# Row maxima of two PSUM banks in one VectorE instruction, with one buffer of two banks in place of two of one

## The chip, the cores and the metric

The kernel runs on one core of one Trainium2 chip. Its engines work side by side, each through its own queue in order: TensorE (PE) multiplies matrices and writes only to PSUM, eight banks of 512 float32 a partition; VectorE (DVE) and ScalarE (ACT) read PSUM; GpSimd (POOL) works beside them; SyncE (SP) issues most DMAs. They meet at semaphores. The metric is device microseconds of one execution, the median of several.

## The reference

A graph step (edge messages, segment sum, GRU-like gates, batch norm) and after it a transformer layer over 1250 nodes of width 512: layer norms, a routed "spatial" attention without a mask, a routed "temporal" attention with a causal mask, a cross attention from the one to the other without a mask, and an MLP. The part that matters here:

```python
H = 8; HD = 64                       # D = 512
q = q.reshape(B, T, H, HD) * HD ** (-0.5)
att = jax.nn.softmax(jnp.einsum('bthd,bshd->bhts', q, k), axis=-1)
o = jnp.einsum('bhts,bshd->bthd', att, v).reshape(B, T, D)
```

with B = 1 and T = S = 1250. The softmax needs, for each of 1250 queries of each head, the maximum over 1250 keys.

## The kernel before

Numbers are carried as pairs of float16 (a high and a low part). The three attentions stand in the list `ATT` as "s" (spatial), "t" (temporal, causal) and "c" (cross). Queries and keys are cut into ten tiles of 125 nodes; keys also into the chunks `CH` of 500, 500 and 250.

A head has two kinds of score products. The first, coarse one serves the row maxima only: TensorE multiplies a tile of 125 queries with a chunk of keys (`maxima`, L986), and VectorE reduces it over the keys (`maxima`, L1825) into `mxs`. When all are there, VectorE reduces the chunks to one maximum a query (L1831), TensorE transposes the 10 columns (`turn`, L1062), and VectorE writes them into the operands as a shift (`shifts`, L1837). The second product gives the shifted scores, keys on the partitions (`scores`, L1018); ScalarE takes the exponential (L1371 to L1380), VectorE or GpSimd makes the low part (`prob_low`, L1817, or L727 and L729), and TensorE multiplies with the values (`weigh`, L1046, 12 small matmuls).

The order is written out by hand and the same on each engine. A head is a loop over its units of scores; a spatial or cross head has 25. I call one turn of that loop a slot. In slot u TensorE issues the scores of unit u + 4, then the next head's maxima that the list `early` gives to this slot, then weighs unit u, and now and then turns finished output rows (L1070). VectorE in slot u normalises what is due (L1849, L1854), makes the low part of unit u + 1 if the list `by` says "dve", reduces the maxima of the slot, and makes the low part of an output (L1863) where due. The maxima of the very first head of an attention stand between the value tiles (L1111) and key tiles (L958) instead (`first`).

`maximum_units` cuts the maxima. Without a mask there are 25 groups a head: 20 of one query tile with 500 keys, and 5 of two query tiles with the last 250 keys each. `early` spreads them over slots 2 to 18, one or two a slot. Group n goes to one of the two banks `M_BANKS` = (5, 6) in turn, so before filling a bank TensorE waits on `a_mx` for reduction n - 2 (the semaphore starts at 2), and VectorE waits on `a_mm` for group n. With a mask there are 18 groups of one tile and up to 500 keys.

The scores use the ring `S_BANKS` of four banks in the order of use, the values' products `O_BANKS`. In `by` the middle slots, from the first to the last with maxima, follow the period wide, dve, wide, low; the others dve, wide, dve. "wide" means one exponential on ScalarE and two passes on GpSimd, "low" two exponentials and one pass on GpSimd, "dve" two exponentials and one pass on VectorE.

Of the kernel before, what the change touches and what calls it, by code (L numbers as in the profile page):

```python
# [36 lines left out]
AX = mybir.AxisListType  # L37
# [5 lines left out]
P = 125  # L43
NT = N // P
# [8 lines left out]
CH = [(0, 500), (500, 500), (1000, 250)]  # L53
# [27 lines left out]
def program(nc, a, out):  # L81

    ctx = ExitStack()
    with ctx:
# [247 lines left out]
        def f_split(name):  # L332
            return LOWS[name][1] + NC
# [63 lines left out]
        def maximum_units(causal):  # L397


            if causal:  # L400
                return [[(t, k0, min(w, (t + 1) * P - k0), 0, (t + 1) * P - k0 <= w)]
                        for t in range(NT) for k0, w in CH if k0 < (t + 1) * P]
            return ([[(t, k0, w, 0, False)] for t in range(NT) for k0, w in CH[0:2]]
                    + [[(t + r, CH[2][0], PB, r * PB, False) for r in range(2)] for t in range(0, NT, 2)])

# [32 lines left out]
        WORD_MIN, WORD_MAX = (BASE * 16 + 1) * WORD, ((NG * NT + BASE) * 16 + NT) * WORD + N  # L438
        S_BANKS, M_BANKS, O_BANKS = (7, 0, 1, 2), (5, 6), (3, 4)
        NS = len(S_BANKS)  # L440
# [309 lines left out]
        def _(pe):  # L750
# [219 lines left out]
            def attention(a, x, source):  # L970
# [3 lines left out]
                def maxima(h, par, e):  # L974

                    k_both, _, q_high, _ = operands(x, par)
                    n = x["a0"] + h * nm + e
                    b = bank[M_BANKS[(x["a0"] + h * nm + e) % 2]]
                    pe.wait_ge(a_mx, n - 2 + 1 + 2)
                    todo = []  # L980
                    for t, k0, w, at, diagonal in x["maxima"][e]:
                        todo.append((b[0:P, at:at + w], q_high[:, t * P:(t + 1) * P], k_both[:, k0:k0 + w]))
                        if diagonal:
                            todo.append((b[0:P, at + w - P:at + w], gain16[0:P, 0:P], mask_t))
                    for m, (o, l, r) in enumerate(todo):
                        mm = pe.matmul(o, l, r, start=(m == 0), stop=(m == len(todo) - 1), skip_group_check=True)  # L986
                    mm.then_inc(a_mm, 1)
# [72 lines left out]
                def turn(h, par):  # L1060
                    pe.wait_ge(m_all, x["h0"] + h + 1)
                    pe.transpose(bank[M_BANKS[0]][0:NT, 0:P], mx[:, par, :], ident[0:P, 0:P]).then_inc(m_t, 1)  # L1062

# [151 lines left out]
        def _(act):  # L1215
# [144 lines left out]
            def exponentials(x):  # L1360
                nu = len(x["units"])

                def exps(hd, u):
# [3 lines left out]
                    b = score_bank("unit", n)  # L1367
                    act.wait_ge(s_sc, n + 1)
                    if BY[n] == "wide":
                        act.wait_ge(p_low, RANK[n] + 1)  # L1370
# [119 lines left out]
        def _(dve):  # L1490
# [318 lines left out]
            def attention(x, a):  # L1809
# [10 lines left out]
                def maxima(h, par, e):  # L1820
                    pieces = x["maxima"][e]
                    t, k0, w, _, _ = pieces[0]
                    b = bank[M_BANKS[(x["a0"] + h * nm + e) % 2]]
                    dve.wait_ge(a_mm, x["a0"] + h * nm + e + 1)
                    dve.tensor_reduce(mxs[:, par, t:t + len(pieces), k0 // 500],  # L1825
                                      b[0:P, 0:len(pieces) * w].rearrange("p (a n) -> p a n", a=len(pieces)), AX.X,
                                      ALU.max).then_inc(a_mx, 1)
# [5 lines left out]
                def shifts(h, par, half):  # L1833
# [4 lines left out]
                        out=operands(x, par)[3][HD:HD + NT, :].rearrange("p (a b) -> p a b", a=NT)[:, t, :],  # L1838
                        in0=bank[M_BANKS[0]][0:NT, 0:P].unsqueeze(1).to_broadcast([NT, NT // 2, P]), scalar=-QK_SCALE,
                        in1=blockdiag[:, t, :], op0=ALU.mult, op1=ALU.mult).then_inc(m_sh, 1)  # L1840
# [252 lines left out]
```

## Time and profile before

| | us |
|---|---|
| median of three executions | 1929.25 (1926.37 to 1933.16) |
| the profiled execution | 1934.8 |
| its span, first to last instruction | 1932.9 |
| TensorE busy (matmuls) | 1708.9 (88%) |
| VectorE busy | 1114.8 (58%) |
| ScalarE busy | 823.9 (43%) |
| GpSimd busy | 1005.0 (52%) |
| row maxima on VectorE, L1825 | 544 instructions, 328.7 |
| row maxima on TensorE, L986 | 704 matmuls |
| mean granted TensorE clock | 0.959 of full |

The page's shares are means over stages with different limits: graph step to about 650 us, spatial attention from about 720 to 1005 us, temporal from about 1105 to 1320 us, cross from about 1370 to 1670 us, MLP to the end. Matmuls overlap and their ends are modelled, so the time of one is read from the difference between the starts of neighbours.

### The profile page before, as it was taken

What the parts mean: (1) busy time and instruction counts of PE and PEld (TensorE: products, weight loads), DVE (VectorE), ACT (ScalarE), POOL (GpSimd) and SP (SyncE); (2) the same over time, 40 slices, a digit from 0 to 9 for tenths busy, and PEclk for the clock granted to TensorE, in tenths of its full rate; (3) what the DMA queues carried; (4) which work ended last, traced back from release to release, by engine and by line L of the source; (5) the groups of instructions that cost most, each with busy time, mean ns of one, the idle gap of its engine ahead of it and who ended that gap; (6) DMA issues with size and microseconds to landing.
All of it is one profiled execution on the core that took longest, in us unless ns stands there. A gap on an engine that the chain in (4) does not pass through costs nothing.

```text
span 1932.9 us, 42796 instructions
## 1 busy us (share of the span) xinstructions
PE 1708.9 (88%) x14784; PEld 1130.2 (58%) x14784; DVE 1114.8 (58%) x1839; ACT 823.9 (43%) x1472; POOL 1005.0 (52%) x1071
## 2 busy tenths in 40 slices
PE   3699999989995889999989988888789999989998
PEld 2366666635553645666665556665457666644565
DVE  6556666540028646788863357774568888677200
ACT  2233333332111633666664435554156676554300
POOL 5666666551300150888876007775238888587000
PEclk9899999989997599999999999999899999999999
DMA  4466666610000340221302003232212122231000
GB/s 115 138 172 177 174 177 174 158 50 22 22 0 9 132 132 8 54 52 32 71 19 81 20 22 65 57 80 105 73 34 49 35 55 50 81 89 44 1 26 26
DMA packets 79615, 139.27 MB, mean 72 GB/s; under 512 B 31191, under 2 KB 37113, under 8 KB 78694
## 3 DMA queue, kind: packets, MB, share of 16 engines
q1 hardware_dynamic: 40810, 76.66, 15.6%
q0 software_dynamic: 35840, 41.15, 8.0%
q10 hardware_dynamic: 2800, 19.20, 2.6%
q8 instruction: 111, 1.82, 0.4%
q14 instruction: 54, 0.44, 0.1%
HBM read 93.16 MB, written 12.80 MB: 55 GB/s over the span
## 4 chain that ended last, share of the span: by engine, by line
PE 70%; DVE 15%; DMA 5%; issue 4%; ACT 2%; SPq 2%; POOL 1%; DVEq 0%; ACTq 0%; POOLq 0%
PE twin L764 14%; PE twin L1018 8%; DVE mxs L1825 6%; PE twin L1046 6%; PE twin L842 5%; PE twin L792 5%; PE twin L986 5%; PE twin L865 5%; PE twin L848 4%; PE twin L958 3%; PE twin L1111 3%; PE twin L912 3%; DMA pages<-pages 3%; DVE pages L1817 2%; SPq L556 2%
## 5 line engine op out<-in xcount | busy, mean ns | idle before, releaser
L1825 DVE TENSOR_REDUCE mxs<-twin 125x1 f32<-125x500 f32 (+2 forms) x544 | 328.7, 640 | 94.8 <-PE twin L986 94.0
L1018 PE MATMUL twin<-pages 128*125 128x500 f16 (+7 forms) x1312 | 317.4, 340 | 41.8 <-DVE pages L1817 35.5
L764 PE MATMUL twin<-pages,slots 128*128 128x500 f16 (+1 forms) x1728 | 318.3, 347 | 21.9 <-POOL slots L688 6.9
L729 POOL TENSOR_TENSOR pages<-scratch,pages 125x500 f16<-125x500 f32 (+1 forms) x237 | 265.2, 1126 | 17.9 <-ACT pages L1376 3.4
L764 PEld LDWEIGHTS twin<-pages,slots 128*128 x1728 | 171.1, 99 | 168.9 <-issue 39.2
L700 POOL DMA_INDIRECT pages<-proj_d,turns x160 | 198.7, 1242 | 110.8 <-PE twin L848 58.4
L727 POOL CAST pages<-scratch 125x500 f16<-125x500 f32 x181 | 108.4, 599 | 243.4 <-ACT scratch L1371 243.2
L680 POOL TENSOR_SCALAR stage<-stage 128x512 f32<-128x512 f32 x113 | 85.1, 753 | 248.0 <-DMA stage<-in_spinT 154.3
L986 PE MATMUL twin<-pages 128*125 128x500 f16 (+3 forms) x624 | 179.2, 347 | 37.1 <-DMA pages<-pages 18.6
L1531 DVE TENSOR_TENSOR pages<-scratch,pages 128x500 f32 (+1 forms) x132 | 93.3, 710 | 178.2 <-ACT pages L1222 175.4
L1288 ACT ACTIVATE pages<-twin 125x1024 f16<-125x1024 f32 x80 | 81.9, 1023 | 205.0 <-PE twin L848 205.0
L1018 PEld LDWEIGHTS twin<-pages 128*125 128x125 f16 (+1 forms) x1312 | 130.5, 136 | 55.2 <-issue 31.1
L1379 ACT ACTIVATE pages<-twin 125x500 f16<-125x500 f32 (+2 forms) x205 | 117.6, 574 | 90.0 <-PE twin L1018 89.6
L1046 PEld LDWEIGHTS twin<-pages 125*128 125x128 f16 x3060 | 129.1, 99 | 31.0 <-POOL pages L729 3.8
L1046 PEld LDWEIGHTS twin<-turns,pages 125*128 125x128 f16 x3060 | 128.2, 98 | 31.1 <-POOL pages L729 3.0
L1634 DVE SCALAR_TENSOR_TENSOR pages<-twin,pages 125x1024 f16<-125x1024 f32 x80 | 97.9, 1224 | 82.8 <-ACT pages L1288 82.8
L1817 DVE TENSOR_TENSOR pages<-twin,pages 125x500 f16<-125x500 f32 (+2 forms) x205 | 132.4, 656 | 22.7 <-ACT twin L1380 21.2
L986 PEld LDWEIGHTS twin<-pages 128*125 128x125 f16 x624 | 80.1, 136 | 106.6 <-DVE mxs L1825 62.6
L1046 PE MATMUL twin<-pages 125*128 125x65 f16 x3060 | 137.2, 193 | 0.7 <-POOL pages L729 0.6
L1046 PE MATMUL twin<-turns,pages 125*128 125x65 f16 x3060 | 135.8, 193 | 2.2 <-POOL pages L729 2.2
L842 PE MATMUL twin<-slots,scratch 128*125 128x512 f16 x480 | 121.0, 389 | 13.7 <-DVE scratch L1642 13.5
L688 POOL TENSOR_TENSOR slots<-stage,slots 128x512 f16<-128x512 f32 x105 | 128.8, 1227 | 8.1
(217 smaller groups left out, 2779.7 us busy)
## 6 DMA issues: line engine op xcount, KB each, us to landing
pages<-pages SPq DMA_DIRECT2D x144, 156.2 KB, 3.0
pages<-in_eaT SPq DMA_DIRECT2D x40, 250.0 KB, 5.1
stage<-in_m1T SPq DMA_DIRECT2D x16, 256.0 KB, 6.0
stage<-in_m2T SPq DMA_DIRECT2D x16, 256.0 KB, 2.6
pages<-pages SPq DMA_DIRECT2D x12, 317.4 KB
turns<-pages SPq DMA_DIRECT2D x12, 317.4 KB
stage<-in_wihT SPq DMA_DIRECT2D x12, 256.0 KB, 2.7
stage<-in_whhT SPq DMA_DIRECT2D x12, 256.0 KB, 2.7
```

Of the source, the lines that this page charges most:

```text
L688: pool.tensor_tensor(lo, raw, hi, ALU.subtract).then_inc(w_split, 1)
L700: pool.indirect_dma_start(gath[:, slot_, :], None, proj_d, bass.IndirectOffsetOnAxis(ap=srcs[:, n * GE + q:n * GE + q + 1], axis=0)).then_ ...
L727: pool.tensor_copy(exps16(x, n, w, 0), exps32(x, n, w)).then_inc(p_high, 1)
L729: pool.tensor_tensor(exps16(x, n, w, 1), exps32(x, n, w), exps16(x, n, w, 0), ALU.subtract).then_inc(p_low, 1)
L764: mm = pe.matmul(bank[c][:, 0:w], slot(u)[:, s, k, bass.ds(i * 128, 128)], split(xp)[:, r, k, n0:n0 + w], start=(m == 0), stop=(m == len(t ...
L842: pe.matmul(out_, x[:, s, q * P:(q + 1) * P], slot("w1b")[:, wt, 0, :], start=(m == 0), stop=False)
L986: mm = pe.matmul(o, l, r, start=(m == 0), stop=(m == len(todo) - 1), skip_group_check=True)
L1018: mm = pe.matmul(o, l, r, start=(m == 0), stop=(m == len(todo) - 1), skip_group_check=True)
L1046: mm = pe.matmul(o_, l, r, start=(u in firsts and m == 0), stop=(u in x["ends"] and m == len(todo) - 1), skip_group_check=True)
L1379: act.activation(exps16(x, n, w, 0), b[0:P, 0:w], ACT.Exp, scale=QK_SCALE)
L1817: dve.tensor_tensor(exps16(x, n, w, 1), score_bank("unit", n)[0:P, 0:w], exps16(x, n, w, 0), ALU.subtract).then_inc(d_low, 1)
L1825: dve.tensor_reduce(mxs[:, par, t:t + len(pieces), k0 // 500], b[0:P, 0:len(pieces) * w].rearrange("p (a n) -> p a n", a=len(pieces)), AX. ...
```

## The change

Without a mask the groups of maxima are cut anew: one group is now a query tile with its first 1000 keys, two matmuls of 500 into the two neighbouring banks 6 and 7 (`M_TWIN` = `twin[3]`), and the last 250 keys of four query tiles (two in the last group) at offsets of 256 in the same two banks. There are 13 groups a head instead of 25, with the same 30 matmuls, and VectorE reduces each with one instruction. As one group fills both banks there is one buffer: TensorE waits for reduction n - 1 before it writes group n. With a mask the groups stay as they are and alternate between the two halves of `M_TWIN`. Bank 5 takes the place of bank 7 in the scores' ring. `early`, `first` and `by` follow from the number of groups: 13 groups lie on slots 3 to 18, and the pattern of exponentials starts one slot later. One wait is added on ScalarE, ahead of exponentials that use the staging buffer of the keys' last chunk.

```diff
@@ -400,8 +400,8 @@
             if causal:
                 return [[(t, k0, min(w, (t + 1) * P - k0), 0, (t + 1) * P - k0 <= w)]
                         for t in range(NT) for k0, w in CH if k0 < (t + 1) * P]
-            return ([[(t, k0, w, 0, False)] for t in range(NT) for k0, w in CH[0:2]]
-                    + [[(t + r, CH[2][0], PB, r * PB, False) for r in range(2)] for t in range(0, NT, 2)])
+            return ([[(t, k0, w, c * 512, False) for c, (k0, w) in enumerate(CH[0:2])] for t in range(NT)]
+                    + [[(t + r, CH[2][0], PB, r * 256, False) for r in range(min(4, NT - t))] for t in range(0, NT, 4)])
 
         u0 = b0 = a0 = h0 = p0 = 0
         for at in ATT:
@@ -436,7 +436,7 @@
         E_TWINS = (twin[0], twin[3])
         BASE, WORD = 16, 2048
         WORD_MIN, WORD_MAX = (BASE * 16 + 1) * WORD, ((NG * NT + BASE) * 16 + NT) * WORD + N
-        S_BANKS, M_BANKS, O_BANKS = (7, 0, 1, 2), (5, 6), (3, 4)
+        S_BANKS, M_TWIN, O_BANKS = (5, 0, 1, 2), twin[3], (3, 4)
         NS = len(S_BANKS)
 
 
@@ -975,15 +975,14 @@
 
                     k_both, _, q_high, _ = operands(x, par)
                     n = x["a0"] + h * nm + e
-                    b = bank[M_BANKS[(x["a0"] + h * nm + e) % 2]]
-                    pe.wait_ge(a_mx, n - 2 + 1 + 2)
-                    todo = []
+                    b = M_TWIN[:, n % 2 * 512:n % 2 * 512 + 512] if x["causal"] else M_TWIN
+                    pe.wait_ge(a_mx, n - 2 + 1 + 2 if x["causal"] else n + 2)
                     for t, k0, w, at, diagonal in x["maxima"][e]:
-                        todo.append((b[0:P, at:at + w], q_high[:, t * P:(t + 1) * P], k_both[:, k0:k0 + w]))
+                        mm = pe.matmul(b[0:P, at:at + w], q_high[:, t * P:(t + 1) * P], k_both[:, k0:k0 + w],
+                                       start=(at % 512 == 0), stop=not diagonal, skip_group_check=True)
                         if diagonal:
-                            todo.append((b[0:P, at + w - P:at + w], gain16[0:P, 0:P], mask_t))
-                    for m, (o, l, r) in enumerate(todo):
-                        mm = pe.matmul(o, l, r, start=(m == 0), stop=(m == len(todo) - 1), skip_group_check=True)
+                            mm = pe.matmul(b[0:P, at + w - P:at + w], gain16[0:P, 0:P], mask_t, start=False, stop=True,
+                                           skip_group_check=True)
                     mm.then_inc(a_mm, 1)
 
                 def bank_free(kind, n):
@@ -1059,7 +1058,7 @@
 
                 def turn(h, par):
                     pe.wait_ge(m_all, x["h0"] + h + 1)
-                    pe.transpose(bank[M_BANKS[0]][0:NT, 0:P], mx[:, par, :], ident[0:P, 0:P]).then_inc(m_t, 1)
+                    pe.transpose(M_TWIN[0:NT, 0:P], mx[:, par, :], ident[0:P, 0:P]).then_inc(m_t, 1)
 
                 def turn_rows(hd, c):
 
@@ -1366,6 +1365,8 @@
                     w = sum(piece[2] for piece in x["units"][u][1])
                     b = score_bank("unit", n)
                     act.wait_ge(s_sc, n + 1)
+                    if h == 0 and u < 4 and BY[n] != "dve" and RANK[n] % R32 == 2:
+                        act.wait_ge(f_lo, f_split(x["n"] + "k"))
                     if BY[n] == "wide":
                         act.wait_ge(p_low, RANK[n] + 1)
                         act.activation(exps32(x, n, w), b[0:P, 0:w], ACT.Exp, scale=QK_SCALE).then_inc(s_exp, 1)
@@ -1819,11 +1820,16 @@
 
                 def maxima(h, par, e):
                     pieces = x["maxima"][e]
+                    n, many = x["a0"] + h * nm + e, len(pieces)
                     t, k0, w, _, _ = pieces[0]
-                    b = bank[M_BANKS[(x["a0"] + h * nm + e) % 2]]
-                    dve.wait_ge(a_mm, x["a0"] + h * nm + e + 1)
-                    dve.tensor_reduce(mxs[:, par, t:t + len(pieces), k0 // 500],
-                                      b[0:P, 0:len(pieces) * w].rearrange("p (a n) -> p a n", a=len(pieces)), AX.X,
+                    if x["causal"]:
+                        out, b = mxs[:, par, t:t + 1, k0 // 500], M_TWIN[0:P, n % 2 * 512:n % 2 * 512 + 512]
+                    elif k0 == 0:
+                        out, b = mxs[:, par, t, 0:2], M_TWIN[0:P, :]
+                    else:
+                        out, b = mxs[:, par, t:t + many, 2], M_TWIN[0:P, 0:256 * many]
+                    dve.wait_ge(a_mm, n + 1)
+                    dve.tensor_reduce(out, b.rearrange("p (a n) -> p a n", a=many)[:, :, 0:w], AX.X,
                                       ALU.max).then_inc(a_mx, 1)
 
                 def all_maxima(h, par):
@@ -1836,7 +1842,7 @@
                     dve.wait_ge(m_t, x["h0"] + h + 1)
                     dve.scalar_tensor_tensor(
                         out=operands(x, par)[3][HD:HD + NT, :].rearrange("p (a b) -> p a b", a=NT)[:, t, :],
-                        in0=bank[M_BANKS[0]][0:NT, 0:P].unsqueeze(1).to_broadcast([NT, NT // 2, P]), scalar=-QK_SCALE,
+                        in0=M_TWIN[0:NT, 0:P].unsqueeze(1).to_broadcast([NT, NT // 2, P]), scalar=-QK_SCALE,
                         in1=blockdiag[:, t, :], op0=ALU.mult, op1=ALU.mult).then_inc(m_sh, 1)
 
                 def normalise(hd, c):
```

TensorE, the first head of the spatial attention: its first maxima between the value tiles. L1111 (now L1110) is a value tile's 12 matmuls, L986 (now L981) the maxima. Before:

```order
L1111 MATMUL twin<-slots,pages 125x512 x36
L986 MATMUL twin<-pages 125x500
L1111 MATMUL twin<-slots,pages 125x512 x12
L986 MATMUL twin<-pages 125x500 x2
L1111 MATMUL twin<-slots,pages 125x512 x12
```

and after:

```order
L1110 MATMUL twin<-slots,pages 125x512 x48
L981 MATMUL twin<-pages 125x500 x2
L1110 MATMUL twin<-slots,pages 125x512 x12
L981 MATMUL twin<-pages 125x500 x2
L1110 MATMUL twin<-slots,pages 125x512 x12
```

The first piece stands behind the fourth value tile instead of the third. The cross attention has the same order.

VectorE, a head of odd number in the spatial attention, from the low part ahead of the maxima to their last one. L1817 (now L1818) is a low part of exponentials, L1825 (now L1832) a reduction of maxima, L1849 and L1854 (now L1855 and L1860) normalise, L1863 (now L1869) is the low part of an output. Before:

```order
L1817 TENSOR_TENSOR pages<-twin,pages 125x500
L1825 TENSOR_REDUCE mxs<-twin 125x1 x5
L1817 TENSOR_TENSOR pages<-twin,pages 125x500
L1825 TENSOR_REDUCE mxs<-twin 125x1 x6
L1817 TENSOR_TENSOR pages<-twin,pages 125x500
L1825 TENSOR_REDUCE mxs<-twin 125x1 x2
L1849 RECIPROCAL rinv<-twin 125x4
L1854 TENSOR_TENSOR orow<-twin,rinv 125x4x64
L1825 TENSOR_REDUCE mxs<-twin 125x1 x4
L1817 TENSOR_TENSOR pages<-twin,pages 125x500
L1825 TENSOR_REDUCE mxs<-twin 125x1 x3
L1863 TENSOR_TENSOR pages<-twin,pages 128x500
```

and after:

```order
L1832 TENSOR_REDUCE mxs<-twin 125x2 x3
L1818 TENSOR_TENSOR pages<-twin,pages 125x500
L1832 TENSOR_REDUCE mxs<-twin 125x2 x3
L1855 RECIPROCAL rinv<-twin 125x4
L1860 TENSOR_TENSOR orow<-twin,rinv 125x4x64
L1818 TENSOR_TENSOR pages<-twin,pages 125x500
L1832 TENSOR_REDUCE mxs<-twin 125x2 x3
L1818 TENSOR_TENSOR pages<-twin,pages 125x500
L1832 TENSOR_REDUCE mxs<-twin 125x2
L1869 TENSOR_TENSOR pages<-twin,pages 128x500
L1832 TENSOR_REDUCE mxs<-twin 125x4 x2
L1832 TENSOR_REDUCE mxs<-twin 125x2
```

The 25 reductions become 13, in runs of 3, 3, 3 and 4 groups in neighbouring slots; ahead of each run stands a slot without maxima and a low part.

## Rows read from the trace of the kernel before

**Rows 1.** The page's chain of waits: shares of the span by engine, by line.

```profile
PE 70%; DVE 15%; DMA 5%; issue 4%; ACT 2%; SPq 2%; POOL 1%; DVEq 0%; ACTq 0%; POOLq 0%
PE twin L764 14%; PE twin L1018 8%; DVE mxs L1825 6%; PE twin L1046 6%; PE twin L842 5%; PE twin L792 5%; PE twin L986 5%; PE twin L865 5%; PE twin L848 4%; PE twin L958 3%; PE twin L1111 3%; PE twin L912 3%; DMA pages<-pages 3%; DVE pages L1817 2%; SPq L556 2%
```

**Rows 2.** Busy time in two stretches: spatial and temporal heads. Columns as named.

```profile
core 0: us, PE busy (x) PEld busy (x) DVE busy (x) ACT busy (x) POOL busy (x), PEclk, DMA share, GB/s
774.00:975.00 201.00, 185.41 (x2607) 136.27 (x2605) 165.56 (x292) 137.92 (x261) 174.13 (x200) 1.00 0.22 50
1160.00:1305.00 145.00, 121.13 (x1706) 96.26 (x1706) 107.97 (x228) 81.95 (x169) 105.56 (x120) 0.99 0.29 67
```

**Rows 3.** TensorE in order of time, head 2. Columns: start, us, instruction, idle before.

```profile
844.50 0.59 PE L986 MATMUL twin<-pages 128*125 128x500 f16 x2
844.93 0.53 PE L1046 MATMUL twin<-pages 125*128 125x65 f16 x12
845.30 0.61 PE L1018 MATMUL twin<-pages 128*125 128x500 f16 x2
845.75 0.37 PE L986 MATMUL twin<-pages 128*125 128x500 f16 x1
845.96 0.53 PE L1046 MATMUL twin<-pages 125*128 125x65 f16 x12
```

**Rows 4.** Groups by line and shape. Columns: shape, count, busy us, mean ns, idle.

```profile
L1825 DVE TENSOR_REDUCE mxs<-twin 125x1 f32<-125x500 f32 x400 | 256.9, 673 | 64.7 <-PE twin L986 63.9
...
L1634 DVE SCALAR_TENSOR_TENSOR pages<-twin,pages 125x1024 f16<-125x1024 f32 x80 | 97.9, 1224 | 82.8 <-ACT pages L1288 82.8
...
L1825 DVE TENSOR_REDUCE mxs<-twin 125x1 f32<-125x250 f32 x24 | 9.8, 407 | 0.0
```

**Rows 5.** The chain of waits, head 2, in order of time. Columns: start, us, what.

```profile
844.66 0.23 PE twin L986
844.89 0.02 issue
...
849.74 0.04 issue
849.78 0.42 PE twin L986
```

**Rows 6.** TensorE in order of time: first and last maxima of three phases.

```profile
776.73 0.42 PE L986 MATMUL twin<-pages 128*125 128x500 f16 x1 [0.39 <-DMA pages<-pages]
...
795.71 0.59 PE L986 MATMUL twin<-pages 128*125 128x250 f16 x4
...
805.76 0.42 PE L986 MATMUL twin<-pages 128*125 128x500 f16 x1 [0.19 <-DMA pages<-pages]
...
825.77 0.59 PE L986 MATMUL twin<-pages 128*125 128x250 f16 x4
...
836.06 0.39 PE L986 MATMUL twin<-pages 128*125 128x500 f16 x1
...
856.59 0.59 PE L986 MATMUL twin<-pages 128*125 128x250 f16 x4
```

**Rows 7.** VectorE, then TensorE, in order of time, after that phase.

```profile
857.00 1.26 DVE L1825 TENSOR_REDUCE mxs<-twin 125x2 f32<-125x500 f32 x2 [0.37 <-PE twin L986]
...
859.12 0.65 PE L1018 MATMUL twin<-pages 128*125 128x250 f16 x4 [0.31 <-DVE pages L1817]
...
860.76 0.61 PE L1018 MATMUL twin<-pages 128*125 128x500 f16 x2 [0.62 <-DVE pages L1817]
```

**Rows 8.** TensorE's waits in total, then two waits in order of time.

```profile
PE twin L986 <- DMA pages<-pages: 18.6, 14, 7.7
...
753.22 0.43 PE L986 MATMUL twin<-pages 128*125 128x500 f16 x1 [1.04 <-DVE mxs L1825]
...
1381.73 0.68 PE L986 MATMUL twin<-pages 128*125 128x500 f16 x1 [7.71 <-DMA pages<-pages]
```

**Rows 9.** VectorE's group by line and shape: the normalising product.

```profile
L1854 DVE TENSOR_TENSOR orow<-twin,rinv 125x256 f32<-125x256 f32 x24 | 10.2, 424 | 0.8
```

## The prediction

> **What bounds the kernel now.** I read the chain of waits first, then the busy time of each engine in the stretches where the changed code runs, then one head of the spatial attention in order of time. In the chain [rows 1] the reader is to see that TensorE makes up 70% and VectorE 15%, and that the row maxima (L1825) alone are 5.9% of the time: the chain runs through them. The windows [rows 2] show that in the spatial heads TensorE is busy 185.4 of 201 us and VectorE 165.6: both are nearly full, and the maxima are where they hand over to each other. The temporal attention (second row) keeps its maxima pieces and its two alternating banks; there TensorE is busy 121.1 of 145 us at a granted clock of 0.99.
>
> One slot in order of time [rows 3] gives TensorE's prices: scores (L1018) 0.45 us, a group of two 500-column maxima (L986) 0.43, of one 0.21, weighing (L1046) 0.37. A slot without maxima costs 0.82, with two pieces 1.25. These are differences of starts, as matmuls overlap (844.93 - 844.50 and so on). A spatial or cross head has 25 slots; in 7 of 8 heads slots 2 to 18 also make the next head's maxima. I call that the phase; it comes 14 times in the two attentions that the change touches. By these prices it needs 16 x 0.82 + 20 x 0.21 + 10 x 0.11 = 18.4 us. It took [rows 6], from the first piece's start to the last one's end (0.43 behind its start), 19.4 us in head 0, 20.4 in a head of odd number and 20.95 in one of even number. So only 1.0 to 2.5 us of a phase are waits or other work (the turning of output rows).
>
> **The change, part by part.**
>
> *The reduction.* Of 500 elements it takes 673 ns, of 250 407 [rows 4]: 1.06 ns an element and a fixed part of 0.14 us. For 1000 I take 673 + 532 = 1205 ns. The lower bound is the elements alone, 1.06 us; the upper the nearest row of VectorE over both banks, L1634 with 1024 elements and a second operand, 1224 ns [rows 4], or 1.35 us if each bank brings its fixed part. VectorE makes 12 fewer reductions in each phase (13, not 25) and saves 12 x 0.14 = 1.7 us there, which counts only where TensorE waits for it.
>
> *The single buffer.* Before, TensorE could fill a bank while VectorE read the other one. Now group n waits until reduction n-1 is over. Where two groups stand in neighbouring slots a closed loop arises: the reduction 1.20 us, 0.04 from its end to the matmul, 0.42 for a first matmul after a wait instead of 0.21 running, 0.21 for the second, 0.02 to the next reduction. The small numbers stand in [rows 5] (849.74 and 849.78 the start after a wait, 844.66 a running one and 844.89 the handing over). That is 1.89 us where the slot's own work is 1.25, so each such pair costs 0.64. Behind the waiting maxima stand, in TensorE's own queue, the weighing of that slot and the scores of the next: nothing overtakes. With an empty slot between two groups the work beside the reduction is 2 x 0.82 us, and the step is 2.07, over 1.89: hidden, but by 0.18 only.
>
> *How often.* 13 groups lie on 17 slots, in runs of 3, 3, 3 and 4 with an empty slot ahead of each run (the order on VectorE shows the runs). So 12 steps: 9 tight and 3 with a gap. From the first group's start to the last one's end: 0.43 + 9 x 1.89 + 3 x 2.07 - 0.21 (the last group is half as long) = 23.4 us.
>
> *What else VectorE has in the gaps.* Before the third run stand a reciprocal and a normalising product (0.42 us, [rows 9]; with its waits about 0.6) and a low part (L1817, 0.6): together 1.2 behind a reduction that ends 1.2 after its group, so the next reduction starts some 0.4 late. 23.8. In odd heads output rows are turned in the gap after slot 13 and the scores of slot 15 then wait for a low part: +0.9. In even heads slot 7 needs the bank that the output's low part (L1863) frees behind a reduction: +0.6.
>
> *Against before.* The first group now stands a slot later, +0.82. Head 0: 23.8 + 0.8 - 19.4 = 5.2. Odd: 24.7 + 0.8 - 20.4 = 5.1. Even: 24.4 + 0.8 - 20.95 = 4.3. Gains: now the last reductions end 1.24 us behind TensorE's last group (858.26 against 857.02, [rows 7]), which then makes TensorE wait twice, 0.31 and 0.62; with one buffer the last half-length reduction ends 0.7 behind, so 0.6 us come back in each head. The first group waits for its operands' DMA now (0.19 with a 0.42 start in [rows 6]; 18.6 us in 14 waits over the kernel, [rows 8], 7.7 of them one wait), and a slot's delay of that group covers that: 0.6 in head 0, as much in each odd one, nothing in the even ones. Net 4.0, 3.9 and 3.7, and per attention 4.0 + 3 x 3.9 + 3 x 3.7 = 26.8; twice 53.6 us.
>
> *The first head's maxima.* They stand between value and key tiles of 1.3 to 2.6 us. Between value tiles a loop of 1.89 fits. At the key tiles VectorE puts a low part ahead of each reduction, which starts 1.9 us after its group; there the present waits of 2.0 us (1.04 the longest) are replaced by others that I sum to 2.7: +0.7 in each of the two attentions, between -2 and +3. In the cross attention the first group stands behind a DMA for 7.71 us [rows 8]; it moves behind one more value tile of 2.6 us, which so fills that wait: -2.6. Together -1.2.
>
> *The rest.* Which exponentials are split by whom shifts by one slot: each head has one more low part on VectorE (0.6 us) and one more second exponential on ScalarE (0.6), both before or in gaps of the phase, and one fewer pair on GpSimd (1.7). VectorE idled 1.67 us ahead of the phase of the head at 867 us, and ScalarE is busy 137.9 of 201 us [rows 2]: nothing, or +0.6 a head (8 us) if that cover is gone. ScalarE's new wait is on the last low part of the keys, which VectorE makes ahead of the shifts that the first scores wait for anyway: nothing. The bank renumbering in the temporal attention: nothing.
>
> *Sum.* 53.6 - 1.2 = +52.4 on the profiled execution's 1934.8 us: 1987. The three timed runs have their median 5.6 lower; I forecast 1982.
>
> The late group's start shows as 0.42 against 0.21 [rows 5]. The Trainium skill (Perfetto Trace Analysis, Optimizing Tensor Performance) says that independent matmul groups should rotate through different PSUM banks, so that their evacuation overlaps the next group; by that rule the change gives up the overlap, and the sum above is its price.
>
> **Rivals.**
>
> *VectorE's saved instructions count (faster).* The maxima are on the chain with 5.9%; if VectorE set the pace of the phase, 12 fewer fixed parts of 0.14 us in 14 phases would give 24 us, with the cross attention's 2.6 some 1903. For it: VectorE 82% busy. Against it: the phase is within 1.0 to 2.5 us of TensorE's own sum, and the loop is closed. The point from which it decides: the tight pair must cost 0.64 - 3.83/9 = 0.21 us or less, that is a 1000-element reduction of 0.77 us or less; [rows 4] speak against it. The Trainium skill (Advanced Engine Details and Errata, The Read-Write Bubble) gives this side its rule: large tiles, several banks read with one instruction, to pay the latency between instructions less often. The trace agrees that there is such a part, 0.14 us of the 673 ns.
>
> *The waits are absorbed (about even).* The ends of matmuls are modelled, and a slot's last ones reach 0.16 us over the next one's start [rows 3]; if weighing and scores really run on into the reduction, and the wait then starts the matmul at the running pace, a tight pair costs 0.64 - 0.21 - 0.16 = 0.27, and 126 x 0.37 = 47 us go: 1935. Against it: VectorE starts 0.02 behind the end that the chain gives [rows 5], so that end is real.
>
> *The clock falls.* With TensorE idle some 20% of a head, the granted clock could sink. For 28 us of own work a head at 0.93 instead of 1.00 that is 2 us, 28 in all: 2010. Against it: at 84% busy the temporal heads show 0.99 [rows 2].
>
> *The reduction across two banks is slower than the sum of its elements*, or a low part falls in each run: 0.15 us in 126 pairs is 19 us: 2001.
>
> **Numbers.** The forecast as worked 0.76, slower reduction or more blocking 0.10, clock 0.06, absorbed 0.04, faster 0.04. If the start after a wait costs nothing extra, 126 x 0.21 = 26 us go: 1956; with the slower reduction and ScalarE's 8 us 2009. The range is 1957 to 2008. A change under 0.3% cannot be told from none; faster 0.05, same 0.03, slower 0.92.
>
> **What would show it.** In the changed profile the two-bank reduction takes 1.2 us; TensorE at the maxima's line waits for VectorE about 9 times in a head, 0.4 us of idle each, and not ahead of a run's first group; starts of neighbouring slots in a run are 1.9 us apart; heads take 34 to 35 us instead of 30.3 and 30.9; the temporal attention stays as it is; the clock stays near 1.00 there. I am wrong if neighbouring slots keep near 1.25 us, if the reduction takes under 0.8 us, or if the excess lies outside the phase.

## The result, and the profile after

| | us |
|---|---|
| median of the changed kernel, four executions | 1994.53 (1990.14 to 1997.31) |
| the kernel before, measured beside it | 1927.81 (1924.71 to 1933.16) |
| ratio | 1.034, 95% interval 1.031 to 1.037 |
| span of the profiled execution | 1993.1 (before 1932.9) |

The change makes the kernel 66.7 us slower; the two profiled spans differ by 60.2. I had forecast +52.4 and 1982, with a range of 1957 to 2008.

The page of the changed kernel: the chain of waits by engine and by line, the counterpart of [rows 1].

```profile
PE 65%; DVE 20%; DMA 5%; issue 4%; ACT 2%; SPq 1%; POOL 1%; DVEq 0%; ACTq 0%; POOLq 0%
PE twin L764 14%; DVE mxs L1832 11%; PE twin L981 7%; PE twin L1017 5%; PE twin L842 5%; PE twin L792 5%; PE twin L865 4%; PE twin L1045 4%; PE twin L848 3%; PE twin L958 3%; PE twin L1110 3%; PE twin L912 3%; DMA pages<-pages 2%; DVE pages L1818 2%; PE twin L891 1%
```

The maxima went from 6% of the chain to 11% on VectorE (L1832, once L1825) and from 5% to 7% on TensorE (L981, once L986), while VectorE's total busy time is the same to 0.1 us (1114.7): the reductions got fewer and the chain goes through more of them.

TensorE's waits: total, times, longest. First the wait for reductions in the kernel before, then three rows of the changed kernel.

```profile
PE twin L986 <- DVE mxs L1825: 18.0, 38, 1.1
```

```profile
PE twin L981 <- DVE mxs L1832: 73.4, 150, 1.1
PE twin L1017 <- DVE pages L1818: 28.3, 54, 0.9
...
PE twin L981 <- DMA pages<-pages: 11.2, 10, 5.1
```

The wait for a reduction went from 18.0 us in 38 times to 73.4 in 150. The wait for the operands' DMA fell from 18.6 [rows 8] to 11.2, that for low parts from 35.5 us (55 times) to 28.3.

The groups by line and shape, changed kernel (mean ns behind the busy us):

```profile
L1832 DVE TENSOR_REDUCE mxs<-twin 125x2 f32<-125x1000 f32 x160 | 191.7, 1198 | 100.3 <-PE twin L981 100.3
...
L1832 DVE TENSOR_REDUCE mxs<-twin 125x4 f32<-125x1000 f32 x32 | 38.4, 1199 | 17.0 <-PE twin L981 16.3
```

1198 ns against the 1205 forecast from [rows 4]: crossing a bank costs nothing that shows, and four pieces of 250 cost as much as two of 500.

The chain of waits of the changed kernel in head 1, in order of time (start, us, what), to be laid beside [rows 5]:

```profile
807.63 0.45 PE twin L1017 x2
808.08 0.44 PE twin L981 x2
808.52 0.02 issue
808.54 1.21 DVE mxs L1832
809.76 0.04 issue
809.80 0.65 PE twin L981 x2
810.45 0.02 issue
810.48 1.21 DVE mxs L1832
811.69 0.04 issue
811.73 0.64 PE twin L981 x2
812.37 0.37 PE twin L1045 x12
812.74 0.45 PE twin L1017 x2
813.19 0.37 PE twin L1045 x12
813.56 0.45 PE twin L1017 x2
814.01 0.44 PE twin L981 x2
```

This is the closed loop. Reduction 1.21, 0.04, the two matmuls after a wait 0.65, 0.02: 1.93 us from group to group in neighbouring slots (809.80 to 811.73), and neither weighing nor scores are on it. After the run of three the chain leaves VectorE and goes through an empty slot of TensorE's own work, where the group's two matmuls take the running 0.44.

Where the 60.2 us of the two profiles lie is read from the starts of the transposes of the maxima (L1062, now L1061). These are the first and the eighth of the spatial attention, before and after:

```profile
767.87 0.27 PE L1062 MATMUL twin<-ident,mx 125*10 125x125 f32 x1
...
980.42 0.27 PE L1062 MATMUL twin<-ident,mx 125*10 125x125 f32 x1 [0.16 <-DVE mx L1831]
```

```profile
765.09 0.27 PE L1061 MATMUL twin<-ident,mx 125*10 125x125 f32 x1
...
1010.73 0.27 PE L1061 MATMUL twin<-ident,mx 125*10 125x125 f32 x1
```

That is 212.55 us before and 245.64 after, +33.1; in the cross attention 213.03 and 246.57, +33.5. All the rest together is 6.4 us shorter, of which 2.9 are in the edge stage, ahead of all changed code, and 3.9 between the temporal transposes, where a DMA wait (8.1 us against 5.5) and a short fall of the clock in the profile before make most of it. I take these two for differences between single profiles, as nothing in the change explains them; the heads' 66.6 us then stand beside the 66.7 of the medians.

### The profile page after: what moved, and what is told of

It is laid out like the page before. It is cut to its first block, busy times and chain, and to the rows that moved or that the text cites. A ratio compares the mean times of both kernels' runs of the same rounds, so it can differ in the third digit from the quotient of the medians.

```text
span 1993.1 us, 42590 instructions
## 1 busy us (share of the span) xinstructions
PE 1726.5 (87%) x14784; PEld 1130.0 (57%) x14784; DVE 1114.7 (56%) x1661; ACT 829.5 (42%) x1486; POOL 986.2 (49%) x1043
## 4 chain that ended last, share of the span: by engine, by line
PE 65%; DVE 20%; DMA 5%; issue 4%; ACT 2%; SPq 1%; POOL 1%; DVEq 0%; ACTq 0%; POOLq 0%
PE twin L764 14%; DVE mxs L1832 11%; PE twin L981 7%; PE twin L1017 5%; PE twin L842 5%; PE twin L792 5%; PE twin L865 4%; PE twin L1045 4%; PE twin L848 3%; PE twin L958 3%; PE twin L1110 3%; PE twin L912 3%; DMA pages<-pages 2%; DVE pages L1818 2%; PE twin L891 1%
## 5 line engine op out<-in xcount | busy, mean ns | idle before, releaser
L1832 DVE TENSOR_REDUCE mxs<-twin 125x2 f32<-125x1000 f32 (+3 forms) x352 | 314.5, 909 | 152.4 <-PE twin L981 131.5
L1017 PE MATMUL twin<-pages 128*125 128x500 f16 (+7 forms) x1312 | 318.9, 342 | 37.0 <-DVE pages L1818 28.3
L729 POOL TENSOR_TENSOR pages<-scratch,pages 125x500 f16<-125x500 f32 (+1 forms) x226 | 251.9, 1119 | 31.0 <-ACT pages L1377 18.4
L727 POOL CAST pages<-scratch 125x500 f16<-125x500 f32 x156 | 93.5, 599 | 328.2 <-ACT scratch L1372 328.2
L981 PE MATMUL twin<-pages 128*125 128x500 f16 (+3 forms) x624 | 169.8, 352 | 85.3 <-DVE mxs L1832 73.4
L1380 ACT ACTIVATE pages<-twin 125x500 f16<-125x500 f32 (+2 forms) x219 | 125.9, 575 | 97.4 <-PE twin L1017 96.4
L981 PEld LDWEIGHTS twin<-pages 128*125 128x125 f16 x624 | 70.7, 135 | 164.3 <-DVE mxs L1832 133.3
L1818 DVE TENSOR_TENSOR pages<-twin,pages 125x500 f16<-125x500 f32 (+2 forms) x219 | 141.7, 657 | 27.5 <-ACT twin L1381 26.1
L1045 PEld LDWEIGHTS twin<-turns,pages 125*128 125x128 f16 x3060 | 127.8, 98 | 35.5 <-POOL pages L729 2.2
```

The lines of the kernel that those rows point to most:

```text
L729: pool.tensor_tensor(exps16(x, n, w, 1), exps32(x, n, w), exps16(x, n, w, 0), ALU.subtract).then_inc(p_low, 1)
L981: mm = pe.matmul(b[0:P, at:at + w], q_high[:, t * P:(t + 1) * P], k_both[:, k0:k0 + w], start=(at % 512 == 0), stop=not diagonal, skip_gro ...
L1045: mm = pe.matmul(o_, l, r, start=(u in firsts and m == 0), stop=(u in x["ends"] and m == len(todo) - 1), skip_group_check=True)
L1380: act.activation(exps16(x, n, w, 0), b[0:P, 0:w], ACT.Exp, scale=QK_SCALE)
L1818: dve.tensor_tensor(exps16(x, n, w, 1), score_bank("unit", n)[0:P, 0:w], exps16(x, n, w, 0), ALU.subtract).then_inc(d_low, 1)
L1832: dve.tensor_reduce(out, b.rearrange("p (a n) -> p a n", a=many)[:, :, 0:w], AX.X, ALU.max).then_inc(a_mx, 1)
```

## The experiments

Every run is timed against the kernel before on the same chip; the ratios have their 95% intervals.

**Is it the length of the loop?** The reduction reads half of each piece, so that its instruction and waits stay in number and place and its duration nearly halves. The kernel leaves out the maxima of the other keys; its exponentials without a mask are scaled by 0.01 (not in this cut) and stay as many.

```diff
-  dve.tensor_reduce(out, b.rearrange("p (a n) -> p a n", a=many)[:, :, 0:w], AX.X,
+  dve.tensor_reduce(out, b.rearrange("p (a n) -> p a n", a=many)[:, :, 0:w if x["causal"] else w // 2], AX.X,
```

> The changed kernel, whose reductions without a mask read only the first half of each piece of keys, 500 elements instead of 1000 (the maxima of the other keys are left out, and the exponentials without a mask are scaled by 0.01 to stay finite; instructions and waits stay the same in number and place). Loop theory: the reduction takes 0.67 us, the step of neighbouring slots 1.40 instead of 1.93, 126 steps: -67 us, a little more at the first heads: 1925 to 1931. Rival, that the excess is the clock, the DMAs or the order of the low parts: 1975 to 1995.

Measured: 1914.16 us, ratio 0.992 (0.990 to 0.994). TensorE in order of time in its head 1:

```profile
805.92 0.64 PE L981 MATMUL twin<-pages 128*125 128x500 f16 x2
...
807.33 0.64 PE L981 MATMUL twin<-pages 128*125 128x500 f16 x2
```

The step is 1.41 us, 0.52 less than 1.93, the 0.52 that the reduction lost (678 ns). The kernel loses 80 us of its time, more than the 67 that 126 steps explain, and comes out 11 us below the range expected. The phases are 5.2 us shorter each, where nine steps make 4.7: TensorE's wait for the bank that the output's low part frees (0.42 us in each even head) is gone too. That is 73 us in 14 phases, and 3 more lie between them. The rival (clock, DMAs, low parts) falls: none of these was touched, and the waits for low parts went only from 28.3 to 24.1 us.

**One buffer without the two-bank instruction.** The kernel before, one-bank groups, with the shorter wait alone.

```diff
-  pe.wait_ge(a_mx, n - 2 + 1 + 2)
+  pe.wait_ge(a_mx, n - 2 + 1 + 2 if x["causal"] else n + 2)
```

> The kernel before, with its 25 groups of one bank, but TensorE waits for the reduction of the group just ahead (n - 1) instead of the one before that, without a mask only. No two-bank instruction. Loop theory: each group now costs 0.67 + 0.04 + 0.42 + 0.02 = 1.15 us in a closed loop, two in eight slots and one in nine: 28.8 us a phase instead of 20.4, 14 phases: +116; the first head's maxima cost some 0.9 us more in about 11 places of two attentions: +20; 2050 to 2085. So one buffer costs more with small groups than with large ones. Rival, that reading two banks at once is what costs: near 1929.

Measured: 2102.49 us, ratio 1.090 (1.088 to 1.093), 17 us above the range expected: in the profiles the heads of both attentions take 133 us more than before, where I had 116, and the stretches ahead of them, with the first heads' maxima, 37 more, where I had 20. Heads take 39.3 to 41.2 us (transposes at 824.14, 863.40, 904.58). TensorE's waits in total:

```profile
PE twin L986 <- DVE mxs L1825: 123.2, 138, 2.6
```

So one buffer alone costs 173 us with small groups, and the kernel with large groups and one buffer has less than half of that loss.

**Two buffers of two banks.** There is no room for them beside the other rings, so both this run and its controls have a smaller ring for the scores (three banks, three units ahead) and one bank for the values' products. First the control with the one-bank groups of before (the cut leaves out that the products' bank is taken as `O_BANKS[0]` throughout):

```diff
-AHEAD = 4
+AHEAD = 3
-  S_BANKS, M_BANKS, O_BANKS = (7, 0, 1, 2), (5, 6), (3, 4)
+  S_BANKS, M_BANKS, O_BANKS = (0, 1, 2), (5, 6), (3,)
-  pe.wait_ge(o_norm, x["b0"] + NC * h + c - 2 + 1 + 2)
+  pe.wait_ge(o_norm, x["b0"] + NC * h + c - 1 + 1 + 2)
```

> The control for the next run: the kernel before (one-bank groups, two banks in turn), but the scores' ring has three banks (0, 1, 2) and runs three units ahead, and the values' products have one bank (3), so that four banks are left for the maxima, of which this run uses two. Both theories expect it slower than before, as the scores run less far ahead and each new chunk of products waits for the normalising of the last: three chunks a head at about 1.5 us, 48 heads: 1990 to 2060.

Measured: 2043.42 us, ratio 1.060 (1.058 to 1.062), as expected. Now the two-bank groups with these rings and two buffers (the rings' lines, as above, and the places where `m_twin` stands for `M_TWIN` are left out):

```diff
+  def m_twin(h, n):
+      return twin[2] if h and n % 2 else twin[3]
-  pe.wait_ge(a_mx, n - 2 + 1 + 2 if x["causal"] else n + 2)
+  pe.wait_ge(a_mx, n - 2 + 1 + 2 if x["causal"] or (h and e) else n + 2)
```

> The changed kernel with the same smaller rings as the control, and its two-bank groups alternating between two buffers of two banks (4 and 5, 6 and 7), but for the first head of an attention, which keeps one. TensorE waits for reduction n - 2. If one buffer is what costs (loop theory), the tight steps of 1.93 us vanish at the maxima, waits at this line fall from 73 us to under 15, and the kernel comes out at the control's time or up to 25 us faster, by VectorE's 1.7 us a phase. If the two-bank instruction itself or the coarser grouping costs, it stays 30 us or more above the control.

Measured: 2009.60 us, ratio 1.043 (1.041 to 1.046), 34 us below its control, 9 more than the most that I had expected, with waits at this line just above the 15 us that I had set. TensorE in order of time, head 2, neighbouring slots, and its waits for reductions in total:

```profile
847.22 0.59 PE L984 MATMUL twin<-pages 128*125 128x500 f16 x2
847.64 0.53 PE L1048 MATMUL twin<-pages 125*128 125x65 f16 x12
848.01 0.61 PE L1020 MATMUL twin<-pages 128*125 128x500 f16 x2
848.47 0.59 PE L984 MATMUL twin<-pages 128*125 128x500 f16 x2
...
PE twin L984 <- DVE mxs L1835: 16.1, 24, 1.1
```

The steps are back at 1.25 us, TensorE's own pace (847.22 to 848.47). The same kernel with one buffer and nothing else changed (`m_twin` always `twin[3]`, wait on n - 1):

> The two-bank groups in the smaller rings, as in the run with two buffers of two banks, but with one buffer only (TensorE waits for reduction n - 1); pattern, groups, rings and instructions are the same, so the difference is the second buffer alone. Loop theory: tight steps of 1.93 instead of 1.25, nine in 14 phases; part of it lies beside the other waits that these rings bring: 40 to 80 us over the run with two buffers, 2050 to 2090. Rival, that the second buffer gave little and the pattern made the difference between that run and its control: 2010 to 2030.

Measured: 2090.35 us, ratio 1.084 (1.081 to 1.087). Its waits for reductions:

```profile
PE twin L984 <- DVE mxs L1835: 68.2, 139, 1.1
```

The second buffer alone is worth some 80 us, the upper end of what was expected: without it a phase is 6.1 us longer, as much as nine steps of 0.68 make. And the control with the changed kernel's pattern of exponentials, because the run with two buffers has that pattern and the first control has not:

> The control with one-bank groups and smaller rings, now with the changed kernel's pattern of exponentials. It splits the 34 us between that control and the run with two buffers of two banks. If these come from VectorE's fewer reductions, this one stays at 2040 or gets slower, as the kernel before did with this pattern (+21): 2035 to 2065. If they came from the pattern, it falls to 2010 to 2020.

Measured: 2039.97 us, ratio 1.057 (1.054 to 1.061). The pattern gives 3 us there, and the two-bank groups with two buffers the remaining 30. With these rings the sum reads: two-bank groups -30, one buffer less +81, together +50, where the kernel itself shows +67.

The -30 is not the price of the instructions alone. TensorE's wait for low parts is 26.6 us in the last control and 13.4 with two buffers, as that pattern and the small groups lie badly to each other. And in these rings the granted clock falls now and then: its mean over the spatial and the cross heads is 0.96 and 0.95 in that control, 0.98 and 0.97 with two buffers and 0.95 and 0.96 with one, against 1.00 and 0.99 in the changed kernel. By these means TensorE stands at 1.2 GHz for 44, 24 and 51 us. My estimate is that at most 10 of the 30 us and 14 of the 81 are the clock's. No run splits what is left of the 30.

**The pattern of exponentials.** The change also moves which units VectorE splits. Alone on the kernel before, with ScalarE's added wait (not in the cut):

```diff
   busy = [e for e in range(nu) if at["early"][e]]
+  busy = busy if at["causal"] else list(range(3, 19))
```

> The kernel before, with the pattern of exponentials of the changed one (middle slots from slot 3, ten low parts on VectorE a head) and ScalarE's added wait; maxima, banks and buffers as before. Loop theory: this part is worth little. It takes away the 1.40 us wait for a low part in the even heads (unit 8 is now the one split by VectorE there, not unit 7) and adds a wait of some 0.9 for the low part of unit 2: 1922 to 1935. Rival, that the pattern costs a good part of the 66 us: 1950 or more.

Measured: 1950.24 us, ratio 1.011 (1.008 to 1.013), as much as the rival asked and not what I expected. The opposite, the changed kernel with the old pattern (`range(2, 19)`):

> The changed kernel, with the pattern of exponentials of the kernel before (the middle slots begin at slot 2 again, so a head has nine low parts on VectorE and not ten, and none for unit 2). The closed loop between a group of maxima and its reduction stays as it is. Loop theory: the 1.93 us steps and about nine waits a head stay; only the 0.67 us wait for a low part that the even heads now show between two heads goes, some 0.9 us in six heads: 1986 to 1991. Rival, that the shifted low parts and not the loop cost most of it: 1950 or less, with heads near 31 us.

Measured: 2037.79 us, ratio 1.057 (1.054 to 1.060): 43 us slower, where I expected 3 to 8 faster. Both expectations failed. TensorE's wait for low parts, in the kernel before, in the kernel before with the new pattern, and in the changed kernel with the old one:

```profile
PE twin L1018 <- DVE pages L1817: 35.5, 55, 1.4
```

```profile
PE twin L1019 <- DVE pages L1820: 55.4, 91, 1.4
```

```profile
PE twin L1018 <- DVE pages L1819: 60.7, 84, 1.9
```

Each pattern suits the spacing of groups that it came with. As I read the traces, a low part that stands in VectorE's queue behind a run of reductions is late; in the changed kernel it stands a slot later, for a unit that is needed a slot later. TensorE's waits for low parts are 32 us longer than in the changed kernel (28.3), the greater part of the 43. Another part is the clock. Busy time and granted clock of that run in head 2, where TensorE waits 1.92 us for a low part (start at 855.47):

```profile
849.00:855.00 6.00, 3.83 (x48) 2.32 (x46) 4.19 (x5) 2.90 (x6) 5.84 (x7) 1.00 0.18 55
855.00:858.00 3.00, 2.54 (x17) 1.73 (x18) 0.32 (x1) 0.59 (x1) 0.99 (x3) 0.51 0.03 5
858.00:861.00 3.00, 3.00 (x19) 1.61 (x18) 1.20 (x1) 1.59 (x3) 1.02 (x1) 0.50 0.00 0
861.00:864.00 3.00, 2.84 (x35) 1.93 (x34) 1.94 (x2) 1.13 (x3) 2.13 (x3) 0.85 0.00 0
```

The granted clock (the column ahead of the DMA's share) goes from 1.00, 2.4 GHz, to 0.50, 1.2 GHz, for 6.8 us. It does not come each time: the wait of 1.92 us comes six times in the two attentions, and after two of them, one at 1009.61, the clock stays at 1.00:

```profile
1003.58:1009.58 6.00, 3.40 (x43) 2.00 (x40) 4.42 (x5) 2.90 (x6) 5.69 (x7) 1.00 0.52 146
1009.60:1012.60 3.00, 2.68 (x32) 1.71 (x32) 1.09 (x1) 1.92 (x4) 1.61 (x2) 1.00 0.03 12
```

The three even heads of the spatial attention take 40.2 and 39.3 us with a fall of the clock and 38.2 without, odd ones 37.3. The changed kernel's waits of 0.47 us leave the clock at 1.00 through all spatial heads.

**What was short in my sum.** The suspicion: the added low part, of unit 2, on VectorE. GpSimd makes it instead (`at["by"][2] = "wide"`):

> The changed kernel, in which GpSimd and not VectorE makes the low part of unit 2 without a mask (nine low parts a head on VectorE again, but the other eight where the changed kernel has them). If my forecast fell short because of that added low part, the 0.67 us wait and the slow start after it go in the even heads, 0.9 us in six of them, and a bit in the others: 1986 to 1991. Rival, that the low part lies beside other work and another one becomes late: 1993 to 1997.

Measured: 1994.38 us, ratio 1.035 (1.033 to 1.038), no change, as the rival had it. Even heads fell from 35.75 to 35.16 us, but odd ones rose from 34.57 to 34.97: in the trace the weighing there waits for GpSimd (`[0.33 <-POOL pages L731]` in one head). On VectorE the low part costs 0.6 us in even heads, of the 0.9 that I suspected; on GpSimd it costs 0.4 in odd ones.

**VectorE's order.** On the kernel before, the groups on slots 3 to 18, old pattern (`first` 3, `busy` from 2), and ScalarE's added wait:

> The kernel before with its 25 groups on slots 3 to 18 instead of 2 to 18, the pattern of exponentials unchanged, and ScalarE's added wait. The first group then no longer waits for its operands (0.19 to 0.55 us and the slow start of 0.2, in 8 heads: -5 us), but 25 groups stand on 16 slots: one more pair of groups next to each other, with up to 0.3 us of wait. 1922 to 1935. Rival, that the place of low parts against groups decides here as it did with the other pattern (+21): 1945 or more.

Measured: 1936.44 us, ratio 1.005 (1.003 to 1.007). The wait for operands fell (18.6 to 13.2 us), the one for low parts rose (35.5 to 39.7): neither theory, a small loss. Then all low parts one slot ahead (the low part of the first head's unit 1 then stands ahead of the loop, not in the cut):

```diff
-  if u + 1 < nu:
-      prob_low(h, par, u + 1)
+  if u + 2 < nu:
+      prob_low(h, par, u + 2)
   elif after:
-      prob_low(after[0], after[2], 0)
+      prob_low(after[0], after[2], u + 2 - nu)
```

> The kernel before, in which VectorE makes the low part of unit u + 2 in slot u instead of u + 1, so one slot's reductions earlier in its queue. TensorE's waits for low parts (35.5 us, 55 times, 1.40 the longest, in even heads) should shrink to under 20 us, if the low part is ready to be made then; ScalarE issues that unit's exponentials in the same slot, and VectorE may now wait for them, with the reductions behind it. Theory, that VectorE's order and not its load makes these waits: 1905 to 1922. Rival, that the head of VectorE's queue waits for ScalarE instead: 1930 to 1960.

Measured: 1907.26 us (six executions), ratio 0.990 (0.987 to 0.992). TensorE's wait for low parts, and the first and the eighth transpose of the spatial attention:

```profile
PE twin L1018 <- DVE pages L1817: 7.8, 20, 0.7
```

```profile
762.25 0.27 PE L1062 MATMUL twin<-ident,mx 125*10 125x125 f32 x1
...
969.27 0.27 PE L1062 MATMUL twin<-ident,mx 125*10 125x125 f32 x1 [0.27 <-DVE mx L1831]
```

From 35.5 us to 7.8: this beats both kernels. The same edit on the changed kernel:

> The changed kernel with VectorE's low parts one slot ahead, as in the run that made the kernel before 22 us faster. My forecast for the change took 0.6 us off each head between two phases and counted the added low part as nothing; the trace shows 28 us of TensorE's waits for low parts and heads of 34.6 and 35.8 us. If the shortfall of some 7 us an attention lies in these waits, they fall under 10 us, the even heads come down to the odd ones, and the 1.93 us steps stay: 1972 to 1984. Rival, that the shortfall lies in the steps themselves: 1990 or more.

Measured: 1975.80 us, ratio 1.025 (1.023 to 1.027), within what was expected. Its waits and the same two transposes:

```profile
PE twin L981 <- DVE mxs L1832: 75.7, 150, 1.1
...
PE twin L1017 <- DVE pages L1818: 7.8, 25, 0.7
```

```profile
766.11 0.27 PE L1061 MATMUL twin<-ident,mx 125*10 125x125 f32 x1
...
1005.93 0.27 PE L1061 MATMUL twin<-ident,mx 125*10 125x125 f32 x1
```

The low parts' waits went from 28.3 to 7.8 us, the loop's stayed. Heads of even number fell by 1.0 us (35.75 to 34.75), of odd number by 0.8 (34.57 to 33.74), all of it between the phases; against what was expected, the even ones stay 1.0 above the odd ones.

But the edit does nearly as much for the heads of the kernel before. With it in both kernels the seven intervals take 207.0 and 239.8 us, +32.8, where they differed by 33.1 without it, and in the cross attention 208.9 and 240.7, +31.8. The medians differ by 68.5 us instead of 66.7. So these waits are a cost that both kernels have, and taking them away leaves the price of the change where it was, 16 us above the 52.4 of my sum.

## Why the prediction was right, and where it was short

*What bounds the kernel.* That TensorE and VectorE hand over at the maxima held: with half the reduction, and nothing else of the order changed, the loss of 66.7 us is gone.

*The reduction.* 1205 ns forecast, 1198 measured.

*The single buffer.* 1.89 us forecast, 1.93 measured; the two matmuls after a wait take 0.65 and not 0.63, and the reduction with its start 1.21. Over 126 steps that is 5 us, but the phases as wholes (next paragraph) are only 0.14 to 0.19 us over the forecast.

*How often.* Nine tight steps a head, at 0.46 or 0.47 us of idle each; none at a run's first group. The trace of the changed kernel shows the phases nearly as forecast: from the first group's start to the last one's end 23.98, 24.84 and 24.59 us in heads 0 to 2, against 23.8, 24.7 and 24.4. The waits that I placed by hand are there: a bank freed by the output's low part in even heads (0.42), a low part behind turned rows in odd ones (0.25).

*Against before: the step that was mis-sized.* I forecast net 4.0, 3.9 and 3.7 us a head and 26.8 an attention; the trace has 33.1 and 33.5. The heads come out at 34.3 us, some 34.6 (odd) and 35.75 (even), where I had said 34 to 35. Of the 6.3 us that are short in the spatial attention, 0.9 lie in the phases, which took 28.6 us more where I had 27.7. The other 5.4 lie between the phases, from one's end to the next one's start. I had called an excess outside the phase a sign of being wrong, and for this part it is one: 9.62, 9.86 and 9.98 us before (into heads 1, 2 and 3), 9.72, 11.17 and 10.04 after. I had counted the slot's delay of 0.82 and gains of 0.6 for the last reduction and 0.6 for the DMA. The first gain was 0.37 (from the last group's end to the first scores of the next head 3.74 us [rows 7], now 3.37), because the shifts and low parts behind that reduction keep their own length. The second was smaller too: in head 3 the DMA still makes TensorE wait 0.16, and the kernel before waits for it in three heads of an attention, not in the four that I counted. And into even heads stands a new wait that I had priced at nothing, with 0.6 a head as its bound.

TensorE in order of time, changed kernel, ahead of the phase of head 2; then VectorE there:

```profile
841.80 0.64 PE L1017 MATMUL twin<-pages 128*125 128x500 f16 x2 [0.67 <-DVE pages L1818]
...
843.93 0.59 PE L981 MATMUL twin<-pages 128*125 128x500 f16 x2
```

```profile
840.09 0.68 DVE L1869 TENSOR_TENSOR pages<-twin,pages 128x500 f16<-128x500 f32 x1 [0.84 <-ACT pages L1386]
...
841.08 0.67 DVE L1818 TENSOR_TENSOR pages<-twin,pages 125x500 f16<-125x500 f32 x1
```

VectorE idles 0.84 us for ScalarE's copy of the output, and the low part of unit 2, now VectorE's, is queued behind it. VectorE's idle time of 1.67 us that I had named as cover is real, but it stands in a head of odd number, just ahead of the phase. In an even head of the kernel before, VectorE idles 0.47 us at that place and 0.84 ahead of the output's low part, and the added low part is queued behind that second wait. An engine's idle time covers an added instruction only if it lies between its operands' arrival and the moment it is needed.

The run with unit 2 on GpSimd shows what this wait is worth: 0.6 us in each even head, of the 1.1 that are short there between the phases (1.31 more than before, where I had 0.22 more); with GpSimd 0.4 come back in each odd head. The run with the low parts ahead does not show the rest, although it takes 5.8 us off the heads of each attention, about as much as my sum lacked. It takes 5.5 and 4.1 off those of the kernel before as well. What makes up the rest between the phases stays open.

*The first head's maxima.* Forecast -1.2 us for both attentions. The cross attention's DMA wait fell from 7.71 to 5.05 us, near the forecast of -2.6; the waits at the key tiles are 0.39, 1.04, 0.38 and 1.04 in the spatial one, 2.9 us where I had summed 2.7.

*Rivals.* "Faster" needed a reduction of 0.77 us; it takes 1.2. The run with half reads has such a reduction (0.68) and is faster than before by 15 us. My sum with that reduction gives 14 us, so the point of decision was placed about right, but this agreement is luck in part: the sum lacks 14 us for the change, and a shorter reduction gave 13 us more than its steps. A gain from two-bank groups exists too, at most 30 us with two buffers. "Absorbed" is out by the 1.93 us step. The clock stayed at 1.00 in the spatial heads. In the first cross head it fell to 0.50 for 3.4 us, after a wait of 1.88 us for the shifts that the kernel before has too, there without a fall; that head takes 35.6 us, the first spatial one 34.3. The two-bank reduction (1198 ns) is no slower than its elements and one fixed part (1205).

## What to carry to other kernels

Before merging two reads of a ring into one larger read, look at who fills the ring. With a second buffer the writer fills ahead while the reader reads; with one buffer each round costs reader plus writer plus both handovers, whatever the busy shares say. Work out that loop against the writer's own time between fills; here it was 1.93 against 1.25 us. Where an engine works in order for several others, moving a short operation one step earlier in its queue (some 20 us here, in either kernel) can be worth more than removing instructions.

## What the runs showed that I had not expected

Moving the pattern of exponentials one slot later costs 21 us in the kernel before and saves 43 in the changed one. A wait of TensorE of 1.92 us came with a fall of the granted clock to 0.50, for 3.4 to 6.8 us, in four of six cases, and with none in the other two; ones of 0.47 us, up to three in a row, with none. One buffer with half as large groups costs 173 us, far more than the 67 of the change.

Two things remain open. Of the heads' 66.6 us the sum had 53.6, and of what it lacks between the phases the runs show a cause only for the 0.6 us in each even head. And the profiled temporal heads differ by 3.9 us between the two kernels; no run was made for it.
